# Splitting most of the packed inputs inside the first attention instead of ahead of it

### What is the reference?

```python
def _L0_xattn_ref(q, k, v, Wq, bq, Wk, bk, Wv, bv, Wo, bo):
    # 16 heads of 8; q is (64, 128, 128), k and v are (64, 77, 128)
    query = _split_heads(q @ Wq + bq)
    key_ = _split_heads(k @ Wk + bk)
    value = _split_heads(v @ Wv + bv)
    logits = jnp.einsum('bhqd,bhkd->bhqk', query, key_) / jnp.sqrt(jnp.asarray(HEAD_DIM, jnp.float32))
    weights = jax.nn.softmax(logits, axis=-1)
    attn = jnp.einsum('bhqk,bhkd->bhqd', weights, value)
    concat = attn.transpose(0, 2, 1, 3).reshape(q.shape[0], -1, EMBED_DIM)
    return concat @ Wo + bo
...
x = x + _L0_xattn_ref(_layernorm(x, axis=-1), ctx_1024, ctx_1024, ...)
x = x + _L0_ffn_ref(_layernorm(x, axis=-1), ...)      # latent attention, then 4 experts
x = x + _L1_xattn_ref(_layernorm(x, axis=-1), ctx_1024, ctx_1024, ...)
x = x + _L1_ffn_ref(_layernorm(x, axis=-1), ...)      # 8 experts, 2 of them per token
```

### What does the change do?

The first stage now loads and splits only the five weight matrices of the first attention (640 columns) and the first 1024 columns of context, which hold those of three groups. It brings one group of tokens ahead of these and three more behind the constants. The first attention does the rest: in each group SyncE brings the 308 columns of context of the group two on (`CTX_W`), 484 columns of the remaining weights (`NEXT_W`) and the tokens of three groups on; ACT and DVE split the context at the end of step b = 2 and the weights at the end of step b = 3. PE waits for the context's split ahead of the key projection, DVE for the tokens ahead of their statistics. SyncE's loop turns every four groups instead of two.

```diff
--- before.py
+++ after.py
@@ -48,6 +48,9 @@
     _n += _w
 CH = 1024
 NSPLIT = -(-_n // CH) * CH
+FIRST_COLS = [(OFF["a_q"], 5 * D), (0, CH)]
+CTX_W = OFF["a_q"] // 16
+NEXT_W = (NSPLIT - OFF["m_q"]) // 16
 NLATE = 2 * E1 * FF
 SMALL = ["bq", "bk", "bv", "n1", "n2", "lg", "lb", "b1"]
 CONSTANTS = ["ident", "ident16", "pickM", "pickS", "maskM", "maskS", "sel", "row0", "cos", "sin", "mhalf", "euler", "zero",
@@ -126,42 +129,48 @@
     return pe.matmul(out, ll, rh, start=False, stop=last, **kw)
 
 
-def load_and_split(nc, c, src, pairs):
-
-
-    n, STAGES = NSPLIT // CH, 4
+def load_and_split(nc, c, src, X, x, pairs):
+
+
+
     hi, lo = c["parts"].hi, c["parts"].lo
     with ExitStack() as ctx:
-        stage = ctx.enter_context(nc.sbuf_tensor("stage", [P, STAGES, CH], F32))
-        loaded = [ctx.enter_context(nc.semaphore(f"loaded{k}")) for k in range(STAGES)]
+        stage = ctx.enter_context(nc.sbuf_tensor("stage", [P, len(FIRST_COLS), CH], F32))
+        loaded = [ctx.enter_context(nc.semaphore(f"loaded{k}")) for k in range(len(FIRST_COLS))]
         hi_done, lo_done = ctx.enter_context(nc.semaphore("hi_done")), ctx.enter_context(nc.semaphore("lo_done"))
         whole, zeroed = ctx.enter_context(nc.semaphore("whole")), ctx.enter_context(nc.semaphore("operands_zeroed"))
         block = ctx.enter_context(nc.Block())
 
         @block.sync
         def _(sp):
-            for k in range(n):
-                wait(sp, lo_done, k - STAGES + 1)
-                sp.dma_start(stage[:, k % STAGES, :], src[:, k * CH:(k + 1) * CH]).then_inc(loaded[k % STAGES], 16)
+            def tokens(g):
+                n = slice(g * GB, (g + 1) * GB)
+                sp.dma_start(X[:, n], x.rearrange("n t d -> t n d")[:, n]).then_inc(c["x_in"][g], 16)
+
+            tokens(0)
+            for k, (first, width) in enumerate(FIRST_COLS):
+                sp.dma_start(stage[:, k, :width], src[:, first:first + width]).then_inc(loaded[k], 16)
             for dst, source in pairs:
                 sp.dma_start(dst, source).then_inc(whole, 16)
+            for g in range(1, 4):
+                tokens(g)
             sp.wait_ge(whole, 16 * len(pairs))
 
         @block.scalar
         def _(act):
-            for k in range(n):
-                act.wait_ge(loaded[k % STAGES], 16 * (k // STAGES + 1))
-                act.activation(hi[:, k * CH:(k + 1) * CH], stage[:, k % STAGES, :], ACT.Copy).then_inc(hi_done, 1)
+            for k, (first, width) in enumerate(FIRST_COLS):
+                act.wait_ge(loaded[k], 16)
+                act.activation(hi[:, first:first + width], stage[:, k, :width], ACT.Copy).then_inc(hi_done, 1)
 
         @block.vector
         def _(dve):
             dve.memset(c["Ks"][:].bitcast(F32), 0.0).then_inc(zeroed, 1)
             dve.memset(c["ng"][:].bitcast(F32), 0.0).then_inc(zeroed, 1)
-            for k in range(n):
+            dve.memset(c["V"][:], 1.0).then_inc(zeroed, 1)
+            for k, (first, width) in enumerate(FIRST_COLS):
                 dve.wait_ge(hi_done, k + 1)
-                dve.tensor_tensor(lo[:, k * CH:(k + 1) * CH], stage[:, k % STAGES, :], hi[:, k * CH:(k + 1) * CH],
+                dve.tensor_tensor(lo[:, first:first + width], stage[:, k, :width], hi[:, first:first + width],
                                   ALU.subtract).then_inc(lo_done, 1)
-            dve.memset(c["V"][:], 1.0).then_inc(zeroed, 1)
             dve.wait_ge(zeroed, 4)
 
         @block.gpsimd
@@ -325,6 +334,25 @@
                 else:
                     engine.dma_start(Ks[r:P:4, p, :, :GB * NK], (kh, kl, kh)[r][:, :GB * NK]).then_inc(sent, 16)
 
+        def context_here(pe, g):
+
+            if g[0] is not None or g[1] > 2:
+                pe.wait_ge(c["ctx_lo"], lin(g, 1, -2))
+                settle(pe, c)
+
+        def tokens_here(dve, g):
+
+            i, r = g
+            dve.wait_ge(c["x_in"][r if i is None and r < 4 else r % 2],
+                        (16 if r < 4 else 16 * (r // 2)) if i is None else i * 16 + 16 * (r // 2))
+
+        def pieces(g, b, nxt2):
+
+            if latent:
+                return []
+            context = [("ctx", lin(g, CTX_W, 2 * CTX_W), CTX_W, lin(g, 1, 0))] if b == 2 and nxt2 and not is_first(g) else []
+            return context + ([("next", lin(g, NEXT_W, OFF["m_q"]), NEXT_W, lin(g, 1, 1))] if b == 3 else [])
+
         @block.tensor
         def _(pe):
             pe.wait_ge(zeroed, 3)
@@ -340,6 +368,7 @@
                     wait(pe, evac, use(g, "x") + 1)
                     mm = product(pe, pP[:, :TG], W.of(f"{tag}_{what}", 0, D), (xh[:], xl[:]))
                 elif what in ("k", "ks") and not latent:
+                    context_here(pe, g)
                     mm = product(pe, pP[:, :GB * KC], W.of("a_k", 0, D), W.of("ctx", lin(g, GB * KC), GB * KC))
                 elif what in ("k", "ks"):
                     pe.wait_ge(lat_lo, lin(g, 1, 1))
@@ -495,6 +524,11 @@
 
         @block.scalar
         def _(act):
+            def piece_hi(name, first, width, count):
+                act.wait_ge(c[name + "_in"], 16 * count)
+                settle(act, c)
+                act.activation(W.hi[:, bass.ds(first, width)], c[name + "_stage"][:], ACT.Copy).then_inc(c[name + "_hi"], 1)
+
             def part(what, g):
 
                 u = use(g, what)
@@ -575,6 +609,8 @@
                 exps(g, p, b, 1)
                 if late:
                     part(what, gw)
+                for piece in pieces(g, b, nxt2):
+                    piece_hi(*piece)
 
             def finish():
                 g = (None, NG - 1)
@@ -586,7 +622,16 @@
 
         @block.vector
         def _(dve):
+            def piece_lo(name, first, width, count):
+                dve.wait_ge(c[name + "_hi"], count)
+                settle(dve, c)
+                dve.tensor_tensor(W.lo[:, bass.ds(first, width)], c[name + "_stage"][:], W.hi[:, bass.ds(first, width)],
+                                  ALU.subtract).then_inc(c[name + "_lo"], 1)
+
             def norm_stats(g):
+                if not latent:
+                    tokens_here(dve, g)
+                    settle(dve, c)
                 for b in range(GB):
                     dve.bn_stats(stats[:, b, :], X[:, bass.ds(lin(g, GB, b), 1), :]).then_inc(ln_st, 1)
                 for b in range(GB):
@@ -763,6 +808,8 @@
                     part(what, gw, (p + far) % 2)
                 if before:
                     divide(gp, bp)
+                for piece in pieces(g, b, nxt2):
+                    piece_lo(*piece)
 
             def finish():
                 g = (None, NG - 1)
@@ -863,16 +910,29 @@
         def _(sp):
             sp.wait_ge(zeroed, 3)
 
-            def begin():
-                stack(sp, (None, 0), 0, "q")
-                stack(sp, (None, 0), 0, "k")
-
-            def step(g, p, b, nxt, nxt2):
-                if b == 0 and nxt:
+            def bring(g, nxt2):
+
+                for b in range(GB):
+                    for name, first, width, count in pieces(g, b, nxt2):
+                        wait(sp, c[name + "_lo"], count - 1)
+                        settle(sp, c)
+                        sp.dma_start(c[name + "_stage"][:],
+                                     c["ins"]["split"][:, bass.ds(first, width)]).then_inc(c[name + "_in"], 16)
+                if g[0] is not None or 1 <= g[1] < NG - 3:
+                    n = bass.ds(lin(g, GB, 3 * GB), GB)
+                    sp.dma_start(X[:, n], c["ins"]["x"].rearrange("n t d -> t n d")[:, n]).then_inc(
+                        c["x_in"][(g[1] + 3) % 2], 16)
+
+            def group(g, p, nxt, nxt2):
+                if not latent:
+                    bring(g, nxt2)
+                if nxt:
                     stack(sp, shift(g, 1), 1 - p, "q")
                     stack(sp, shift(g, 1), 1 - p, "k")
 
-            walk(sp, begin, step, lambda: None)
+            stack(sp, (None, 0), 0, "q")
+            stack(sp, (None, 0), 0, "k")
+            groups(sp, group, 4)
 
 
 TS, SUB = 256, 2
@@ -2678,8 +2738,12 @@
         operand("Ks", [P, 2, HQ, TG], F16)
         operand("V", [P, 2, GB, H, HD + 1], F32)
         operand("ng", [P, 2, 8, 8], F16)
-        load_and_split(nc, c, ins["split"], [(X[:], ins["x"].rearrange("n t d -> t n d")), (small[:], ins["small"])]
-                       + [(c[k][:], ins[k]) for k in CONSTANTS])
+        c["ctx_stage"], c["next_stage"] = YW[:, :CTX_W], YW[:, CH:CH + NEXT_W]
+        c["x_in"] = [ctx.enter_context(nc.semaphore(f"x_in{k}")) for k in range(4)]
+        for name in ("ctx", "next"):
+            for what in ("in", "hi", "lo"):
+                c[f"{name}_{what}"] = ctx.enter_context(nc.semaphore(f"{name}_{what}"))
+        load_and_split(nc, c, ins["split"], X, ins["x"], [(small[:], ins["small"])] + [(c[k][:], ins[k]) for k in CONSTANTS])
         with nc.cleanup_on_exit():
             narrow_attention(nc, c, X, Y, False)
         narrow_attention(nc, c, X, Y, True)
```

### Where does the old version spend its time?

The page is one execution under the profiler, slowest core; times in us unless marked ns, Lnnn a source line. Parts: engine busy times, 40 slices in busy tenths (PEclk is TensorE's granted clock), DMA queues, the critical chain, the costliest instruction groups (busy, mean ns, idle before and its releaser), DMA issues. The chain is left out here.

```text
span 2100.6 us, 63340 instructions
## 1 busy us (share of the span) xinstructions
PE 1518.0 (72%) x22193; PEld 1118.0 (53%) x22194; DVE 1354.4 (64%) x3743; ACT 1174.2 (56%) x2974; POOL 791.9 (38%) x836
## 2 busy tenths in 40 slices
PE   0688888838888878885218866887877873888881
PEld 0466666615555555554217754665565662766770
DVE  4677777648877777765435546778788763555554
ACT  2466666614544445445218866987778861665660
POOL 0000000023323223222764542466666666555551
PEclk9999999959999999997559987999999976999996
DMA  7111100000001010000112220011100102232227
GB/s 225 33 32 31 32 24 31 19 16 32 21 29 33 17 32 24 25 32 12 37 60 64 66 58 28 22 35 38 40 30 30 32 27 63 67 87 74 61 61 242
DMA packets 110895, 100.88 MB, mean 48 GB/s; under 512 B 17828, under 2 KB 98599, under 8 KB 110657
## 3 DMA queue, kind: packets, MB, share of 16 engines
q1 hardware_dynamic: 88736, 67.57, 10.8%
q0 software_dynamic: 12928, 25.60, 3.5%
q10 hardware_dynamic: 8992, 4.47, 0.7%
HBM read 43.25 MB, written 32.96 MB: 36 GB/s over the span
## 5 line engine op out<-in xcount | busy, mean ns | idle before, releaser
L2563 POOL DMA_INDIRECT e_back<-e_out_rows,e_G x142 | 150.5, 1060 | 127.6 <-DVE e_out_rows L2592 89.8
L1524 ACT ACTIVATE w_weights<-w_pS,w_ng 128x77 f32<-128x77 f32 x512 | 157.9, 338 | 36.7 <-DVE w_ng L1622 36.3
L672 DVE TENSOR_REDUCE m_mx<-m_pM 128x8 f32<-128x1024 f32 x128 | 155.7, 1216 | 22.1 <-PE m_pM L380 22.1
L534 ACT ACTIVATE m_PT<-m_pS 128x1024 f32<-128x1024 f32 x128 | 130.4, 1019 | 58.9 <-PE m_pS L409 57.6
L2584 DVE TENSOR_TENSOR e_gl<-e_g,e_gh 128x512 f16<-128x512 f32 x142 | 97.9, 689 | 87.9 <-issue 41.7
L1132 POOL DMA_INDIRECT e_rows<-re_R,re_index x128 | 126.7, 990 | 62.7 <-issue 38.4
L534 ACT ACTIVATE a_PT<-a_pS 77x1024 f32<-77x1024 f32 x128 | 130.5, 1019 | 17.4 <-PE a_pS L409 12.2
L2536 ACT ACTIVATE e_gh<-e_pU 128x512 f16<-128x512 f32 x142 | 86.1, 607 | 88.4 <-PE e_pU L126 32.7
L784 POOL TENSOR_SCALAR a_var<-a_aggr 128x4 f32<-128x4 f32 x16 | 3.1, 193 | 337.6 <-DVE a_aggr L598 337.6
L124 PE MATMUL e_pL<-YW,e_gh 128*128 x568 | 111.6, 224 | 24.5 <-DVE e_gl L2584 19.2
L672 DVE TENSOR_REDUCE a_mx<-a_pM 128x8 f32<-128x616 f32 x128 | 101.5, 793 | 32.8 <-PE a_pM L380 32.8
(11 more groups left out here) (399 smaller groups left out, 5678.4 us busy)
## 6 DMA issues: line engine op xcount, KB each, us to landing
e_G<-e_rows SPq DMA_DIRECT2D x106, 132.0 KB
e_B<-e_back SPq DMA_DIRECT2D x16, 512.0 KB, 6.9
stage<-in_split SPq DMA_DIRECT2D x13, 512.0 KB, 4.5
Qs<-a_qh SPq DMA_DIRECT2D x128, 32.0 KB
Qs<-m_qh SPq DMA_DIRECT2D x128, 32.0 KB
Ks<-m_kh SPq DMA_DIRECT2D x32, 128.0 KB
YW<-e_back SPq DMA_DIRECT2D x16, 256.0 KB
w_stage<-in_late SPq DMA_DIRECT2D x16, 256.0 KB
```

The costliest lines, as they stand in the source:

```text
L534: act.activation(PT[:NK, b % 2, 8 * half:8 * half + 8, :], pS[:NK, :, :], ACT.Exp, scale=float(1.0 / np.sqrt(HD))).then_inc(exp_done, 1)
L672: dve.tensor_reduce(out=mx[:, 8 * half:8 * half + 8], in_=pM[:, :, :NK], op=ALU.max, axis=AX.X).then_inc(m_max, 1)
L1524: ac = act.activation(weights[:, b % 2, n, :], pS[:, n // HB, n % HB, :KC], ACT.Exp, bias=ng[:, b % 2, n:n + 1], scale=float(WD) ** -0.5, ...
L2563: pool.indirect_dma_start(out=back, out_offset=bass.IndirectOffsetOnAxis(ap=G[:, r, s, D:D + 1].bitcast(I32), axis=0), in_=out_rows[:, r, ...
```

### How long did it take before?

| | before |
|---|---|
| median of 3 runs | 2115.55 us (2097.69 to 2117.55) |
| profiled execution | 2102.64 us, span 2100.6 us |
| PE busy, whole span | 1518.0 us (72%) |
| DVE busy | 1354.4 us (64%) |
| ACT busy | 1174.2 us (56%) |
| 100 to 200 us (first attention): PE, DVE, ACT busy | 87.31, 75.37, 62.61 us |
| 25 to 50 us (loading): PE, DVE, ACT busy | 0.00, 4.81, 0.00 us |

### Did it help?

Change in run time: -1.6%.

Over 10 runs each, the kernel took 2075.07 us after the change (2068.07 to 2081.63) and 2109.69 us before it (2097.69 to 2117.55). The ratio is 0.9842, with a 95% interval of 0.9817 to 0.9867: 28 to 39 us less. The profiled executions have spans of 2071.7 and 2100.6 us, 28.9 us apart.

The account below looks back on a forecast made before the run. The prediction took the SyncE queue to set the end of the start, and PE, 87% busy, to dominate the first attention. It summed 2115.5 - 33 + 10 = 2092 us, range 2075 to 2106 us.

Parts of the forecast that it names:

- Step 1: Loading stage ahead of the first attention: its end moves from 45.75 us to near 13 us, giving back about 33 us.
- Step 2: First attention: splits on ACT and DVE delay PE by 0.4 us and 0.25 us per group, 10 us over 16 groups.
- Step 3: SyncE queue, first attention: loads hold stacking 3 us beyond slack in 15 groups, adding 45 us; slower by over 1%: 0.05.

### Why was the prediction right in direction and too cautious in size?

It forecast 2092 us (2075 to 2106); 2075.07 us was measured, at the lower bound of the range (0.07 us inside). The four differences listed under "What is left" below all made the forecast gain smaller than the measured one.

**The main cause of the outcome: most of the loading has left the stage in which nothing else runs.** Before, that stage moved 11.82 MB in its 46 us (mean 257 GB/s) while PE did nothing; after, 2.20 MB in 11.5 us. The first attention began at 11.53 us where it had begun at 45.75 us, and the kernel went from 2109.69 to 2075.07 us. With the tokens alone brought by group it began at 30.91 us, with the weights and the context alone at 25.92 us; the two gains, 14.8 and 19.8 us, add up to the whole. Everything behind the first attention kept its length in the two profiled executions (1673.3 and 1673.5 us). In those of the four variants that were run besides, the same unchanged stages took 1677 to 1686 us, so a total can be compared over many runs only, and a stage by its own length.

**Step 1, "the start is given back, about 33 us": right, with one reading left half said.** It measured 34.22 us. The prediction reckoned the new end from the number of issues, and that held: the constants are issued 0.47 us apart, the last ends at 9.31 us, and the three groups of tokens behind them took 1.54 us instead of the 3 us allowed. It also named the held queue, the 15.81 us in the issue of the small table, among what set the old end. With the tokens issued last and nothing else changed, so that nothing was held and the constants went out 16.5 us earlier, the attention still began at 45.71 us and the kernel took 0.9995 of the time before. The hold was the tokens' bytes on their way; it was no cost beside them. The 7 us of small issues are a cost beside the bytes: they are in the old start in either order, and they are most of the 11.53 us of the new one.

**Step 2, "10 us are lost in 16 groups": mis-sized, it was 5.14 us, and the parts differ more than the sum.** The durations were right: ACT took 0.45 us for 308 columns and 0.59 for 484, DVE 0.48 and 0.66 us. The delay was right too: behind the split of 308 columns the second group of score matmuls came 0.49 us later (0.4 us had been forecast). What failed was the step from this delay to PE's time: it was added whole, though in the same step PE had stood 0.37 us for the low part of the output (a_ol), which was ready by the time PE now came to it. That gave 0.41 us back, and the step grew from 4.75 to 4.83 us. The step behind the 484 columns grew from 5.79 to 5.82 us where 0.25 us had been forecast. Over the stage the steps behind the splits make about 1.8 us of the 5.14 us.

The rest comes from what the prediction put at nothing. About 1.7 us lie in the step with the next group's statistics and values, which grew from 6.1 to 6.2 us to 6.2 to 6.4 us. In it DVE's statistics end later (2.22 instead of 2.06 us into the step), and PE waits 0.31 instead of 0.20 us for the low part of the keys (a_kl). The step grew by 0.1 to 0.2 us with the tokens alone brought by group, without any split, and by about 0.1 us with the columns alone. Common to the three kernels are the small instruction ahead of the statistics and SyncE's longer loop; which of them does it was not tried. About 1.5 us fell at the end: PE waited 0.88 us for keys stacked late, the granted clock was then 0.50 from 367 to 370 us, and two steps took 5.42 and 6.20 us instead of 4.75, while the very last one was 0.65 us shorter. So there was some luck in missing by only 5 us: the splits cost less than a fifth of what the prediction had for them, and two costs that it did not have made up for part of that.

That the slack behind the splits was real, and finite, was shown by making each split twice: the second copy of the same work cost 1.7 us a group, where everything that the change put in costs 0.3, the wait for the maxima rose from 5.1 to 28.7 us, and the attention took 431.3 us instead of 386.65. Part of that, in the groups of 25 to 26 us and at the end, is the clock. Behind the weights' split PE had waited 0.92 us for a_ol before the change; it waited 0.59 us after it, and still 0.59 us with each split twice, since DVE makes a_ol behind the delayed copy of the maxima and is held back with it.

**Step 3, the way to a slower kernel by late queries and keys: came once instead of fifteen times.** The prediction priced it at 3 us in each of 15 groups. The queue carried the load of a group (652 KB: 154 + 242 + 256; the prediction's 654 does not agree with its own terms, which add up to 662) beside the stacking, and PE's wait for the stacked keys rose from 2.9 to 3.7 us in the whole attention. The one new wait, 0.88 us ahead of the last group, is the one behind which the clock fell, so it seems to have cost more than its own length. It stands in the one profiled execution of the kernel after; with the columns alone by group it did not occur.

**What is left.** The forecast lay 17 us above the measurement. The attention's 5 us and the start's 1 us are the two terms above. About 6 us are the base: the forecast started from 2115.5 us, the median of three runs, and ten runs have 2109.69 us. The other 5 to 6 us are the difference between the gain of the two profiled executions (28.9 us) and that of the medians (34.6 us, interval 28 to 39): the one before was 7.0 us below the median of its kernel, the one after 1.3 us. Runs of one kernel lie some 20 us apart, and the longer ones tend to have the lower granted clock (before: 2107.05 us at 0.905, 2122.88 us at 0.898). What moves the clock between runs was not looked for.

### What carries over to other kernels?

A long loading stage in which the compute engines idle is paid in bytes and in issues (here 7 us for 15 small loads): move the bytes behind the first work that can start, since reordering the issues in front of it gave nothing (0.9995 here). Work moved into a pipelined loop is priced step by step: find the next wait that the same engine has in that step, and count only what exceeds it, unless the same delay pushes that wait back too. Such slack is used once; the second helping of the same work cost 1.7 us per group where the first, with all else that the change brought, had cost 0.3. Look also at the last groups, where the steps are shorter and a queue that was in time before can be late.

### What did the runs show of the hardware?

A SyncE issue of a 64 KB load took 0.43 us when the queue was free, and one of 11.5 KB (the small table) took 15.81 us behind 4 MB of tokens in rows of 512 bytes and 0.43 us ahead of them: here the time of an issue told of the queue's backlog, not of the issued transfer.

Before the change the loads from HBM ran at about 290 GB/s for most of the tokens, mostly at 120 to 147 GB/s while the small loads were issued 0.47 us apart, and at 406 to 431 GB/s in three slices of 1.15 us early in the blocks of columns (DMA share in tenths and GB/s in 40 slices of 0 to 46 us):

```profile
DMA  0779999798989899879979999999999835557510
GB/s 0 85 267 406 431 413 281 232 306 335 370 235 374 335 313 274 313 292 313 347 260 297 301 305 292 297 289 290 292 290 290 248 120 140 145 147 236 111 5 0
DMA packets 6097, 11.82 MB, mean 257 GB/s; under 512 B 1361, under 2 KB 2257, under 8 KB 6097
```

The Trainium skill, DMA: Bandwidth & Descriptors, section "Where 436 GB/s comes from", says that for loads from HBM the memory's share per core, about 358 GB/s, binds. The mean of 257 GB/s lies below that and does not test it, as it includes stretches limited by issues. The three slices, with one core at work, lie above it.

TensorE's granted clock was 1.00 from 100 to 300 us, in the first attention, before and after the change. It fell to 0.58 on average over 210.5 to 214.5 us (that is, mostly the lower level, 1.2 GHz) in the kernel with each split made twice. Ahead of it PE had stood idle 1.05 and 1.20 us in two steps, waiting for the maxima, and 0.59 us for a_ol. The matmuls of the key projection (L127 to L129, 308 columns) took 0.41 to 0.46 us there instead of 0.30 us. In the kernel after, the clock fell to 0.50 from 367 to 370 us, behind idle times of 0.88 us for the keys and 0.37 us for a_ol, and was back at 1.00 from 370 to 376 us, after PE had been busy without a gap. The Trainium skill, TensorE: Matmul & The Clock Gate, Part 1, describes a default that is throttled and that activity releases, which the two falls and the return agree with. So a delay on another engine or a queue can cost twice here: as a wait of PE, and as a slower PE behind it.
